# Silu and softplus of a chunk by their own tables in one ScalarE stretch, three B products on GpSimd at units 3, 5, 7

## The chip, the cores and the metric

One Trainium2 chip, all 8 cores, each with 4 of the 32 images. The metric is the device time in microseconds of the slowest core. The engines named here are TensorE (PE), VectorE (DVE), ScalarE (ACT), GpSimd (POOL) and SyncE (SP), which issues all DMAs. Each engine runs its own queue in order and waits on semaphores.

## The reference, cut to what matters

Four layers follow each other on x of 32 x 32 x 56 x 56: a 3x3 convolution with a softmax mixture (L0), a Mamba block (L1), a depthwise 5x5 convolution (L2), and four sweeps of 1D convolutions over lines (L3). The change lies in L1, of which this is the core (two groups of channels share the weights):

```python
xc = conv(xi)                                  # 4 taps, per channel
u = silu(xc + conv_b)
x_dbl = u @ W_x.T
dt = softplus(x_dbl[..., :dt_rank] @ W_dt.T + b_dt)
Bs, Cs = x_dbl[..., dt_rank:dt_rank + 16], x_dbl[..., dt_rank + 16:]
A = -exp(A_log)
def step(h, (dt_t, B_t, C_t, u_t)):
    h = exp(dt_t[..., None] * A) * h + (dt_t * u_t)[..., None] * B_t[:, None, :]
    return h, einsum('bdn,bn->bd', h, C_t)
y = scan(step) + u * D_skip
out = (y * silu(z)) @ W_out.T
```

## The kernel before

`conv_programs` (L0) runs first, `part_spatial` (L2's end and L3) last. Between them `scan_programs` cuts a core's work into J = 28 chunks of T = 448 positions (image q = j % 4, stretch c = j // 4) and each chunk into 8 units (4 groups of states x 2 halves of the channels). All orders are written out by hand, one Python loop `for j, for u` for each engine. For a unit:

- ScalarE `decay` (L1061) makes exp(dt * A) into one of two pairs of PSUM banks: two ACTIVATEs. It waits until the scan two units back is done (L1058). `put_in` (L1045) copies the carried state into column 0 of the unit's input.
- The B row is spread over the partitions by a matmul into the one bank BK (`spread_b`, L864), so these go one at a time: each waits until the reader of the one before is done, in the order of `SPREAD_ORDER`. The product of B with dt*u is made by VectorE straight from BK (`times_b`, L1171), or, for the units of `POOL_UNITS` (1, 4, 7), by GpSimd (L1256) from a copy that ScalarE makes (`copy_b`, L1033). It lands in one of `DB_SLOTS` = 5 buffers.
- VectorE `scan` (L1185) runs the recurrence, in the order: `times_b(gu+1)`, at u = 2 `gate(j-1)` (L1158), `scan(gu)`, then `between.vector`.
- GpSimd `times_c` (L716) multiplies with C, one unit behind; TensorE `add_states` (L878) sums two units; `skip_d` (L869), `out_proj` (L849) and ScalarE `out_copy` (L1023) end the chunk.

What a chunk needs first is made two or three chunks ahead: `uz` (L802, L807) projects into banks 0 and 1; silu is made from exponentials and logarithms of one table set: ScalarE exp (L940), VectorE 1 + e with a clamp (`silu_denominators`, L1150), ScalarE ln (L947) and exp (L954), VectorE the product (`silu`, L1139). `dt_proj` (L814) gives softplus its input: ScalarE relu, abs, exp, two roundings, ln (L962, L964, L970, L976, L982, L988), GpSimd three sums (L1220, L1227, L1236), then `dtu` (L1243). SP stores dt and dt*u and spreads them by DMA (L755, L768). `bc_proj` (L823, L825) gives B and C; B goes into three bf16 parts (`b_upper` L1003, `minus_upper` L832, `b_middle` L1009, `minus_middle` L839, `b_lower` L1015), C goes to DRAM and back (`c_copy` L995, L736, L748). On every wait for banks 0 and 1, `uz` and `between` rely on s_silu, s_ab and the like.

Class `Between` puts other work into a chunk: for q = 0 the norm of the next stretch, q = 1 the projection of the last one (with `scale`, `add` and `stats` on VectorE), q = 2 and 3 rows of the depthwise convolution (`tensor_rows`, L1493, 15 matmuls in `D_SLOTS` = 4 parts at u = 2 to 5, copied by `scalar_rows` L1519 at u = 5). `tensor_done` waits for it before `uz(j+3)` at u = 6. The TensorE loop is

```python
for n, unit in SPREAD_AT.get(u, ()): spread_b(...)  # 0: unit 4, 2; 2: unit 7; 6, 7: the next chunk's 0, 1
if u == 0: dt_proj(j + 2)
if u == 2: bc_proj(j + 1); spread_b(j * UNITS_M + 5); out_proj(j - 1)
if u == 3: skip_d(j); spread_b(j * UNITS_M + 6)
if u == 4: minus_upper(j + 1); add_states(j * NG)
if u == 5: add_states(j * NG + 1); minus_middle(j + 1)
```

Of the kernel before, what the change touches and what calls it, by code (L numbers as in the profile page):

```python
# [455 lines left out]
DB_SLOTS = 5  # L456
# [15 lines left out]
ARENA = HS_PAD * (UNITS_M + 2) + T1 * DG * (UNITS_M + DB_SLOTS) + T * (DG * 4 - 2 + 4 * QUADS + C_SLOTS * HALF_UNITS + 4 + XS_SLOTS + U_SLOTS + Z_SLOTS)  # L472

def scan_programs(nc, I, M, arena, early, bank, pairs, XH, XM, ksel, beta, s_xh, s_silu, s_om, s_ab, s_bc, between):
# [55 lines left out]
    TEMPS = M.sb("TEMPS", [P, 6, T])  # L531
    XR, EE, VV, YG = (TEMPS[:, i, :] for i in range(4))
    ER, LL = EE, VV
    SE = TEMPS[:, 4:6, :]
# [255 lines left out]
    def tensor(pe):  # L790
        def uz(k):
# [140 lines left out]
    def scalar(act):  # L932
        def silu_exp(k):

            if k >= J:
# [20 lines left out]
        def dt_raw(k):
            if k >= J:
                return
            act.wait_ge(s_dtp, k + 1)  # L960
# [1208 lines left out]
```

## Time and profile before

| | us |
|---|---|
| median of 2 runs | 1126.96 (1126.11 to 1127.82) |
| the profiled execution | 1120.91 |
| its span, slowest core (core 2) | 1119.0 |
| spans of the other cores | 1112.4 to 1118.5 |
| first scan starts, last ends (core 2) | 154.3, 859.9 |
| busy over the span: PE, DVE, ACT, POOL | 865.8, 800.2, 773.2, 699.6 |
| mean granted TensorE clock (share of full) | 0.846 |

The profiled time is the span and about 2 us around it. Busy time is the union of an engine's instructions; the idle time before an instruction is put down to what ended it.

### The profile page before, as it was taken

The numbers are of one execution on the slowest core, as the hardware profiler recorded it, in microseconds if no ns is written. First come the engines' busy times: TensorE is split into PE (matmuls) and PEld (weight loads), VectorE is DVE, ScalarE is ACT, GpSimd is POOL, SyncE is SP. The second block draws the span as 40 slices with busy tenths as digits, with TensorE's granted clock in tenths as the row PEclk, the third lists the DMA queues.
The fourth block names the chain that finished last, engine by engine and source line by source line (L and its number), as shares of the span: only waits on it lengthen the run. The fifth ranks groups of instructions, "written<-read, shape, count | busy, mean of one in ns | idle before, by whom it ended". The sixth has DMA issues, their size and how long they took to land. (4 is left out here: it accounts for less than half of the span.)

```text
span 1119.0 us, 19358 instructions; the slowest of 8 cores (1112.4 to 1119.0 us)
## 1 busy us (share of the span) xinstructions
PE 865.8 (77%) x6733; PEld 356.1 (32%) x6733; DVE 800.2 (72%) x914; ACT 773.2 (69%) x1766; POOL 699.6 (63%) x494
## 2 busy tenths in 40 slices
PE   0999757766678777877866777777678889999995
PEld 0443211211122122222211222222122357767773
DVE  4253169899988999999999999999997732222222
ACT  1247678788877887787788778878853187654275
POOL 5100159899988999999899899999986200000001
PEclk9999857678777788888878888788878889999998
DMA  7800197778877678877878878877781100000001
GB/s 166 171 1 1 46 204 176 180 160 189 183 155 175 159 179 173 177 174 166 176 173 180 189 159 179 191 173 160 162 180 25 25 2 2 3 2 3 3 3 59
DMA packets 45364, 136.60 MB, mean 122 GB/s; under 512 B 12792, under 2 KB 18802, under 8 KB 45010
## 3 DMA queue, kind: packets, MB, share of 16 engines
q1 hardware_dynamic: 45266, 135.36, 54.2%
q8 instruction: 53, 0.87, 0.3%
q14 instruction: 45, 0.37, 0.1%
HBM read 107.81 MB, written 16.11 MB: 111 GB/s over the span
## 5 line engine op out<-in xcount | busy, mean ns | idle before, releaser
L1185 DVE TENSOR_TENSOR_SCAN a_arena<-k_pair,a_arena 128x898 f32<-128x898 f32 x224 | 448.7, 2017 | 18.4 <-ACT k_pair L1061 11.9
L716 POOL TENSOR_TENSOR a_arena<-a_arena 128x896 f32<-128x896 f32 x223 | 393.2, 1779 | 24.5 <-PE k_bank L878 16.2
L1061 ACT ACTIVATE k_pair<-a_arena,a_a_neg 128x448 f32<-128x448 f32 x448 | 265.2, 625 | 11.8 <-DVE a_arena L1185 10.7
L864 PE MATMUL k_bank<-a_B,a_sel 96*128 96x448 bf16 x224 | 100.6, 449 | 133.7 <-ACT a_BS L1033 89.6
L1171 DVE TENSOR_TENSOR a_arena<-k_bank,a_arena 128x896 f32<-128x896 f32 x140 | 150.7, 1077 | 20.8 <-PE k_bank L864 13.2
L1256 POOL TENSOR_TENSOR a_arena<-a_BS,a_arena 128x896 f32<-128x896 f32 x84 | 149.5, 1780 | 3.2 <-PE k_bank L878 2.3
L878 PE MATMUL k_bank<-a_arena,k_ksel 128*32 128x448 f32 x896 | 132.2, 672 | 24.4 <-POOL a_arena L716 22.8
L1812 POOL TENSOR_TENSOR d_OUT<-d_OUT,d_X3BC 128x896 f32<-128x896 f32 x3 | 6.3, 2086 | 220.8 <-ACT d_OUT L1946 220.8
L864 PEld LDWEIGHTS k_bank<-a_B,a_sel 96*128 96x128 bf16 x224 | 22.6, 101 | 289.3 <-ACT a_BS L1033 155.4
L1819 PE MATMUL k_bank<-d_warm 128*128 128x448 bf16 (+1 forms) x266 | 91.7, 374 | 0.0
L247 PE MATMUL k_bank<-a_arena 96*128 96x448 f32 x168 | 69.4, 569 | 28.8 <-DMA a_arena<-a_arena 28.8
L1493 PE MATMUL k_bank<-k_X,k_w_d 64*64 64x208 f32 (+7 forms) x414 | 89.8, 398 | 0.0
L312 ACT ACTIVATE k_X<-a_XH 32x112 f32<-32x112 f32 x112 | 45.3, 404 | 56.3 <-DVE a_XH L357 53.8
L2020 DVE TENSOR_TENSOR d_ROWS_T<-k_pair,d_ROWS_T 128x56 f32<-128x56 f32 x109 | 23.6, 217 | 77.2 <-PE k_pair L1870 77.2
L2020 DVE TENSOR_TENSOR d_COLS_T<-k_pair,d_COLS_T 128x56 f32<-128x56 f32 x109 | 23.6, 217 | 76.8 <-PE k_pair L1870 76.8
L1831 PE MATMUL k_pair<-d_BIASED,d_eye 128*64 128x56 f32 x872 | 63.4, 224 | 1.4 <-ACT d_BIASED L1919 1.4
L1033 ACT ACTIVATE a_BS<-k_bank 128x448 f32<-128x448 f32 x84 | 44.8, 533 | 26.7 <-PE k_bank L864 26.7
L1870 PE MATMUL k_pair<-d_COLS_T,d_wr 128*64 128x52 f32 (+1 forms) x1308 | 60.9, 228 | 0.0
L1870 PE MATMUL k_pair<-d_ROWS_T,d_wr 128*64 128x52 f32 (+1 forms) x1308 | 60.9, 228 | 0.0
L1493 PEld LDWEIGHTS k_bank<-k_X,k_w_d 64*64 64x64 f32 (+1 forms) x414 | 39.3, 161 | 54.4 <-issue 53.7
L352 DVE TENSOR_TENSOR a_arena<-k_bank,a_arena 128x448 f32<-128x448 f32 x28 | 17.4, 624 | 52.8 <-PE k_bank L247 52.8
L814 PE MATMUL k_bank<-a_arena,a_w_dtp 128*128 128x448 f32 x56 | 49.6, 988 | 6.6 <-DVE a_arena L1139 6.5
(196 smaller groups left out, 1459.8 us busy)
## 6 DMA issues: line engine op xcount, KB each, us to landing
a_arena<-c_scratch SPq DMA_DIRECT2D x224, 224.0 KB, 5.8
a_arena<-dd_scratch SPq DMA_DIRECT2D x108, 448.0 KB, 7.8
dd_scratch<-a_arena SPq DMA_DIRECT2D x28, 448.0 KB, 4.1
a_arena<-a_XH SPq DMA_DIRECT2D x112, 56.0 KB, 6.7
a_arena<-a_arena SPq DMA_DIRECT2D x12, 232.0 KB, 11.5
a_arena<-a_arena SPq DMA_DIRECT2D x12, 174.0 KB, 14.9
a_arena<-dd_scratch SPq DMA_DIRECT2D x8, 224.0 KB, 5.1
a_arena<-cw_scratch SPq DMA_DIRECT2D x4, 392.0 KB, 6.3
```

The costliest lines, as they stand in the source:

```text
L247: ins = nc.tensor.matmul(CV[u % 3][:, 0:CHW], wconv[:, kw, :], stv[:, i, c * ROWS:(c + 1) * ROWS, kw:kw + W], start=(kw == 0), stop=(kw == 2))
L716: eng.tensor_tensor(HC[:, gu % 4, :, :], CS[:, g % C_SLOTS, gu % HALF_UNITS, :].unsqueeze(1).to_broadcast([P, DG, T]), HS[:, gu % UNITS_M, ...
L864: nc.tensor.matmul(BK[:, 0:T], sel[:, u, :], B3[:, k % 2, :], start=True, stop=True).then_inc(s_bsp, 1)
L878: ins = nc.tensor.matmul(Y[C * q:C * (q + 1), 0:T], ssum[:, :], HC[:, gu % 4, q % DG, :], start=False, stop=(pair % NG == NG - 1))
L1061: ins = nc.scalar.activation(decays(gu, dg), DDB[:, k % 2, br * DG + dg, 0, :], ACT.Exp, scale=a_neg[:, a:a + 1])
L1171: nc.vector.tensor_tensor(DB[:, gu % DB_SLOTS, :, 1:], BK[:, 0:T].unsqueeze(1).to_broadcast([P, DG, T]), DDB[:, k % 2, br * DG:(br + 1) * ...
L1185: nc.vector.tensor_tensor_scan(h, pairs[gu % 2][:, DA_AT:DA_AT + DG * T1], b, 0.0, ALU.mult, ALU.add).then_inc(s_scan, 1)
L1256: nc.gpsimd.tensor_tensor(DB[:, gu % DB_SLOTS, :, 1:], row.unsqueeze(1).to_broadcast([P, DG, T]), DDB[:, k % 2, br * DG:(br + 1) * DG, 1, ...
L1493: ins = nc.tensor.matmul(to[:, :, w0 * B:w1 * B], w_d[src, t, dst], rhs[:, :, (w0 + band) * B:(w1 + band) * B], start=(n == 0), stop=(n == ...
L1819: nc.tensor.matmul(IDLE[:, 0:width], warm[:, 0:P], warm[:, 0:width], start=True, stop=True)
L1831: nc.tensor.matmul(CV[n % 2][m0:m0 + HALF_M, 0:STEP], eye[:, m0:m0 + HALF_M], BIASED[:, p % 2, at:at + STEP], start=True, stop=False)
L1870: ins = nc.tensor.matmul(CV[n % 2][m0:m0 + HALF_M, lo * B:hi * B], w, buf[:, at + (lo + band) * B:at + (hi + band) * B], start=False, stop ...
```

## The change

`softplus(k)`: loads the set softplus and makes dt from bank 0. `exp_set` loads natural_log_exp_and_others again. All three stand at u = 0, for chunk j + 2, ahead of `decay(at + 1)`. The ladders of exponentials, the two VectorE steps and the three GpSimd sums go away; `dtu` moves to u = 3, with DD doubled.
- GpSimd's B products are those of units 3, 5, 7, made at u = 1, 3, 5. The order of spreads is 0, 1, 2, 3, 5, 4, 7, 6. `DB_SLOTS` is 6, and `put_in` serves two units at a time.
- TensorE: `bc_proj` moves from u = 2 to u = 0, behind `dt_proj`; `minus_upper` to u = 2 (so do `c_copy` and `b_upper`, to u = 1); `Between`'s matmuls begin at u = 3, with the depthwise rows in 3 parts.

```diff
-DB_SLOTS = 5
+DB_SLOTS = 6
-POOL_FIRST, POOL_EVERY, POOL_N = 1, 3, 3
+POOL_FIRST, POOL_EVERY, POOL_N = 3, 2, 3
-POOL_AT = {2: (0, POOL_UNITS[1]), 4: (0, POOL_UNITS[2]), 7: (1, POOL_UNITS[0])}
-SPREAD_ORDER = (0, 1, 4, 2, 3, 7, 5, 6)
+POOL_AT = {1: (0, POOL_UNITS[0]), 3: (0, POOL_UNITS[1]), 5: (0, POOL_UNITS[2])}
+SPREAD_ORDER = (0, 1, 2, 3, 5, 4, 7, 6)
...
@@ tensor
+        spread_b(0)
         dt_proj(1)
+        spread_b(1)
         uz(2)
-        spread_b(0)
-        spread_b(1)
...
                 if u == 0:
                     dt_proj(j + 2)
+                    bc_proj(j + 1)
+                    spread_b(at + 2)
+                if u == 1:
+                    if j > 0:
+                        add_states(j * NG - 1)
+                    spread_b(at + 3)
+                if u == 2:
+                    minus_upper(j + 1)
+                    spread_b(at + 5)
+                    out_proj(j - 1)
+                if u == 3:
+                    spread_b(at + 4)
+                    between.tensor(pe, j, u)
+                    spread_b(at + 7)
+                    skip_d(j)
+                if u == 4:
+                    add_states(j * NG)
+                    between.tensor(pe, j, u)
+                    spread_b(at + 6)
+                if u == 5:
+                    minus_middle(j + 1)
+                    add_states(j * NG + 1)
+                    between.tensor(pe, j, u)
+                if u == 6:
+                    spread_b(at + UNITS_M)
                     between.tensor_done(pe, j)
                     uz(j + 3)
                 if u == 7:
                     add_states(j * NG + 2)
+                    spread_b(at + UNITS_M + 1)
...
@@ scalar
+        def silus(k):
+            ge(act, s_sum, NG * (k - U_SLOTS) + 1)
+            ge(act, s_yg, k - Z_SLOTS + 1)
+            act.wait_ge(s_uz, 2 * k + 1)
+            nc.scalar.preload_act_table_set(SILU_SET)
+            nc.scalar.activation(U[:, k % U_SLOTS, :], UZ[0][:, 0:T], ACT.Silu, bias=conv_bias[:, 0:1]).then_inc(s_silu, 1)
+            act.wait_ge(s_uz, 2 * k + 2)
+            nc.scalar.activation(SZ[:, k % Z_SLOTS, :], UZ[1][:, 0:T], ACT.Silu, bias=vcol[:, 1:2]).then_inc(s_silu, 1)
+        def softplus(k):
+            nc.scalar.preload_act_table_set(SOFTPLUS_SET)
             act.wait_ge(s_dtp, k + 1)
+            ge(act, s_dst, 16 * (k - 1))
+            nc.scalar.activation(DD[:, k % 2, 0, :], DTP[:, 0:T], ACT.Softplus, bias=b_dt[:, 0:1]).then_inc(s_dt, 1)
...
         for j in range(J):
+            at = j * UNITS_M
             for u in range(UNITS_M):
                 if u == 0:
+                    silus(j + 2)
+                    softplus(j + 2)
+                    exp_set(j + 2)
+                if u % 2 == 1:
+                    put_in(at + u + 1)
+                decay(at + u + 1)
                 if u == 1:
+                    copy_b(at + 3)
                     c_copy(j + 1)
                     b_upper(j + 1)
+                if u == 2:
+                    copy_b(at + 5)
                 if u == 3:
                     out_copy(j - 1)
                 if u == 4:
+                    copy_b(at + 7)
                     b_middle(j + 1)
                 if u == 5:
                     b_lower(j + 1)
                 between.scalar(act, j, u)
...
@@ vector
-                if u < 2:
-                    silu(j + 2, u)
-                if u == 7:
-                    silu_denominators(j + 3)
...
@@ gpsimd
-                if u == 5:
-                    sp_rest(j + 2)
-                if u == 7:
-                    log_full(j + 2)
-                    dt_sum(j + 2)
+                if u == 3:
                     dtu(j + 2)
...
-D_SLOTS = 4
+D_SLOTS = 3
...
@@ Between.tensor
-            if u == 2:
-                pe.wait_ge(s_ab, min(j + 3, CHUNKS))
+            if u == 3:
+                pe.wait_ge(s_dt, min(j + 3, CHUNKS))
-            if q >= 2 and c >= 1 and 2 <= u < 2 + D_SLOTS:
+            if q >= 2 and c >= 1 and 3 <= u < 3 + D_SLOTS:
```

The first two chunks go by the same functions ahead of the loop; there the three loads end with one `exp_set(0)`. For the last two values of j nothing is left to make ahead, and the stretch falls away.

## Rows read from the trace of the kernel before

**Rows 1.** Windows: stretch, length, busy of PE, PEld, DVE, ACT, POOL, clock, DMA
```profile
0.00:154.34 154.34, 106.06 (x324) 46.24 (x324) 54.56 (x116) 69.88 (x156) 28.13 (x28) 0.92 0.40 89
154.34:859.87 705.53, 524.57 (x2514) 154.27 (x2514) 664.68 (x509) 561.10 (x1247) 657.11 (x460) 0.79 0.77 170
```

**Rows 2.** Windows of four chunks in a row, q = 0, 1, 2, 3 of c = 3
```profile
460.41:484.84 24.43, 17.74 (x82) 4.81 (x82) 23.92 (x20) 21.85 (x48) 24.20 (x18) 0.86 0.78 172
484.84:510.44 25.60, 18.66 (x81) 5.05 (x81) 25.46 (x24) 21.33 (x47) 25.16 (x19) 0.80 0.81 180
510.44:535.24 24.80, 19.50 (x104) 6.27 (x104) 23.39 (x19) 19.65 (x45) 22.23 (x16) 0.86 0.80 174
535.24:561.08 25.84, 20.34 (x105) 6.41 (x105) 23.63 (x18) 20.08 (x46) 23.90 (x18) 0.87 0.79 169
```

**Rows 3.** Groups by line: busy us, mean ns, idle before and its end
```profile
L1150 DVE SCALAR_TENSOR_TENSOR a_TEMPS<-a_TEMPS,k_bank 128x896 f32<-128x896 f32 x28 | 29.9, 1066 | 19.7 <-ACT a_TEMPS L940 19.7
...
L716 POOL TENSOR_TENSOR a_arena<-a_arena 128x896 f32<-128x896 f32 x223 | 393.2, 1779 | 24.5 <-PE k_bank L878 16.2 <-DVE a_arena L1185 6.8 <-issue 0.2
```

**Rows 4.** VectorE in order of time (start, us) in chunk q = 3 of rows 2
```profile
541.45 0.66 DVE L1139 SCALAR_TENSOR_TENSOR a_arena<-k_bank,a_vcol,a_TEMPS 128x448 f32<-128x448 f32 x1
542.03 1.08 DVE L1171 TENSOR_TENSOR a_arena<-k_bank,a_arena 128x896 f32<-128x896 f32 x1
543.02 0.62 DVE L1158 TENSOR_TENSOR a_TEMPS<-k_bank,a_arena 128x448 f32<-128x448 f32 x1
543.56 3.94 DVE L1185 TENSOR_TENSOR_SCAN a_arena<-k_pair,a_arena 128x898 f32<-128x898 f32 x2
...
556.80 1.09 DVE L1171 TENSOR_TENSOR a_arena<-k_bank,a_arena 128x896 f32<-128x896 f32 x1 [1.13 <-PE k_bank L864]
```

**Rows 5.** ScalarE in order of time: the one table load, then chunk q = 3
```profile
3.73 1.28 ACT L290 ACT_TABLE_LOAD   x1 [3.73 <-POOL a_XH L216]
5.03 0.39 ACT L292 ACTIVATE a_arena<-a_arena 56x224 f32<-56x224 f32 x1
...
540.28 0.62 ACT L962 ACTIVATE a_TEMPS<-k_bank,a_b_dt 128x448 f32<-128x448 f32 x1
540.79 0.62 ACT L964 ACTIVATE a_TEMPS<-k_bank,a_b_dt 128x448 f32<-128x448 f32 x1
...
552.43 1.18 ACT L1061 ACTIVATE k_pair<-a_arena,a_a_neg 128x448 f32<-128x448 f32 x2
```

**Rows 6.** TensorE in order of time, same chunk
```profile
537.93 1.86 PE L814 MATMUL k_bank<-a_arena,a_w_dtp 128*128 128x448 f32 x2
...
543.65 0.96 PE L823 MATMUL k_bank<-a_arena,a_w_bc 128*32 128x448 f32 x2
...
545.08 0.36 PE L864 MATMUL k_bank<-a_B,a_sel 96*128 96x448 bf16 x1
...
548.16 1.02 PE L869 MATMUL k_bank<-a_arena,a_diag_d 128*128 128x448 f32 x2 [0.73 <-ACT k_XM L1023]
...
549.30 1.64 PE L1493 MATMUL k_bank<-k_X,k_w_d 64*64 64x208 f32 x8
...
553.62 0.96 PE L878 MATMUL k_bank<-a_arena,k_ksel 128*32 128x448 f32 x8
```

**Rows 7.** ScalarE, then VectorE in order of time ahead of the loop
```profile
123.40 0.63 ACT L940 ACTIVATE a_TEMPS<-k_bank,a_minus_bias 128x448 f32<-128x448 f32 x1
...
152.12 1.19 ACT L1061 ACTIVATE k_pair<-a_arena,a_a_neg 128x448 f32<-128x448 f32 x2
...
154.34 2.03 DVE L1185 TENSOR_TENSOR_SCAN a_arena<-k_pair,a_arena 128x898 f32<-128x898 f32 x1
...
159.03 2.02 DVE L1185 TENSOR_TENSOR_SCAN a_arena<-k_pair,a_arena 128x898 f32<-128x898 f32 x1
```

**Rows 8.** DMA issues of the page: KB each, median us from issue to landing
```profile
dd_scratch<-a_arena SPq DMA_DIRECT2D x28, 448.0 KB, 4.1
...
a_arena<-dd_scratch SPq DMA_DIRECT2D x8, 224.0 KB, 5.1
```

More of the change, by code:

```diff
@@ L526, in scan_programs @@
     CS = arena.cut(C_SLOTS, HALF_UNITS, T)
-    DD = arena.cut(2, T)
+    DD = arena.cut(2, 2, T)
     XS = arena.cut(XS_SLOTS, T)
@@ L530, in scan_programs @@
     SZ = arena.cut(Z_SLOTS, T)
[L531 to L534, printed above, removed]
+    YG = M.sb("YG", [P, T])[:, :]
     B3 = M.sb("B3", [PARTS_P, 2, T], BF16)
@@ L796, in uz @@
             ge(pe, s_silu, 2 * k)
-            ge(pe, s_ab, k)
+            ge(pe, s_dt, k)
             ge(pe, s_bc, 1 if k == 1 else k - 1)
@@ L856, in spread_b @@
             k, u = gu // UNITS_M, gu % UNITS_M
-            if u == 0:
+            first = u == SPREAD_ORDER[0]
+            if first:
                 pe.wait_ge(s_lo, k + 1)
@@ L862, in spread_b @@
             else:
-                ge(pe, s_db, N_VECTOR * k + (VECTOR_UNITS.index(before) + 1 if u else 0))
+                ge(pe, s_db, N_VECTOR * k + (0 if first else VECTOR_UNITS.index(before) + 1))
             nc.tensor.matmul(BK[:, 0:T], sel[:, u, :], B3[:, k % 2, :], start=True, stop=True).then_inc(s_bsp, 1)
@@ L984, in sp_log, with exp_set @@
-        def sp_log(k):
-            if k >= J:
-                return
-            act.wait_ge(s_er, k + 1)
-            nc.scalar.activation(LL, VV, ACT.Ln, scale=-1.0, bias=1.0).then_inc(s_ll, 1)
+            nc.scalar.preload_act_table_set(SOFTPLUS_SET)
+            act.wait_ge(s_dtp, k + 1)
+            ge(act, s_dst, 16 * (k - 1))
+            nc.scalar.activation(DD[:, k % 2, 0, :], DTP[:, 0:T], ACT.Softplus, bias=b_dt[:, 0:1]).then_inc(s_dt, 1)
+        def exp_set(k):
+            if k < J:
+                nc.scalar.preload_act_table_set(EXP_SET)
@@ L1190, in vector @@
                 nc.vector.memset(t[:, at:at + 1], 0.0).then_inc(s_da0, 1)
-        silu_denominators(0)
-        silu(0, 0)
-        silu(0, 1)
-        silu_denominators(1)
-        silu(1, 0)
-        silu(1, 1)
-        silu_denominators(2)
         times_b(0)
@@ L1263, in keep @@
             pool.wait_ge(s_scan, k * UNITS_M + (half + 1) * HALF_UNITS)
-            ge(pool, s_in, k * UNITS_M + (half + 1) * HALF_UNITS)
+            ge(pool, s_in, (k * UNITS_M + (half + 1) * HALF_UNITS) // 2)
             units = slice(half * HALF_UNITS, (half + 1) * HALF_UNITS)
@@ L1525, with __init__ @@
 class Between:
-    def __init__(self, norm, s_xh, projection, depthwise, s_ab):
+    def __init__(self, norm, s_xh, projection, depthwise, s_dt):
         n_center, n_variance, n_again, n_square, n_deviation, n_scale = norm
@@ L1607, in part_scans @@
     n_sync, n_tensor, n_vector, n_gpsimd = norm_weights(nc, I, L, early, bank, center, beta, projection.w_c, projection.bias_p)
-    s_ab = L.sem("minus_abs_ready")
+    s_dt = L.sem("dt_ready")
     s_bc = L.sem("bc_ready")
-    between = Between(input_norm, s_xh, projection, depthwise, s_ab)
+    between = Between(input_norm, s_xh, projection, depthwise, s_dt)
     setup, scans = scan_programs(nc, I, L, Arena(arena), early, bank, pairs, XH, XM, ksel, beta, s_xh, s_silu, s_om,
-                                s_ab, s_bc, between)
+                                s_dt, s_bc, between)
     w_sync, w_tensor, w_scalar, w_vector, w_gpsimd = setup
```

200 lines of the change are left out of this document (24 added, 176 removed).

## The prediction, on record before the result

> **What bounds the kernel now.** I read first the windows, to split the span: 154.3 us ahead of the first scan, 705.5 us of scan loop, 259 us behind it [rows 1]. The change touches the loop and the last part of the first stretch. In the loop VectorE is busy 664.7 of 705.5 us (94%), GpSimd 657.1, ScalarE 561.1, TensorE 524.6 at a granted clock of 0.79 [rows 1]. Chunk by chunk, VectorE is busy 23.9 of 24.4 us and 25.5 of 25.6 in q = 0 and 1, but 23.6 of 25.8 in q = 3 [rows 2]: the first two are VectorE's, the last two also wait. The group of four takes 100.7 us. Then I read the engines in order of time, for the pitch at which each instruction follows the one before, and for who releases whom. In q = 3 VectorE waits 1.13 us for a spread that stands in TensorE's queue behind the last depthwise part [rows 4]. So VectorE is the bound, by a small margin over GpSimd, and one TensorE chain already shows.
>
> **What goes away.** VectorE loses L1150 (29.9 us in 28, 1.07 each [rows 3]; its pitch in the queue is about 1.0) and two L1139, of pitch 542.03 - 541.45 = 0.58 [rows 4]: 1.0 + 2 x 0.58 = 2.2 us a chunk. The loop's 664.7 / 28 = 23.7 us a chunk become 21.6. GpSimd loses three sums and ScalarE ten ACTIVATEs; ScalarE is no bound (561 of 705), GpSimd no longer one. If nothing else waited, that would be 28 x 2.2 = 61 us plus the 41 us of idle time at most.
>
> **What comes in: one closed stretch on ScalarE.** A load costs 1.28 and the next ACTIVATE starts 0.02 behind it [rows 5]. An ACTIVATE of 448 columns from PSUM with a bias takes 0.62, pitch 0.52 [rows 5]; I take that for Silu and Softplus. Stretch: 1.28 + 0.53 + 0.63 + 1.30 + 0.63 + 1.30 = 5.7 us, in which no decay is made. A page of the Trainium skill, ScalarE: Activation LUTs, section What ACT_TABLE_LOAD costs, adds a drain of about 1.38 us to a load of 1.283 (2.66 together). The load of rows 5 agrees with the 1.283 and shows no drain behind it; by 2.66 the stretch would be 4.1 us longer.
>
> **One chunk by hand**, t = 0 where VectorE starts its product for unit 1. Pitches: scan S 1.93 (two in 3.94), product T 0.98, gate 0.54 [rows 4]; decay 1.19 (pitch 1.10) [rows 5]; GpSimd 1.75 for the product with C [rows 3] and for its B product, of the same shape.
> 1. S(6) of the chunk before ends at -2.8 (S(7) and T(0) follow it). decay(0) waits for it and ends at -1.6. The stretch runs to 4.15, decay(1) to 5.35. VectorE would want S(1) at T(1) + S(0) + T(2) = 3.9; it gets it at 5.4. **Stall 1.5.** TensorE in the meantime: dt_proj from 0.4 (silu), 0.9 to 1.9 us, hidden behind the second silu and load; bc_proj, now ahead of spread(2) in the queue, from 543.65 to 545.08, 1.4 to 1.7 us; spread(2) 0.36 [rows 6]: done at 3.3 to 4.6, T(2) done by 5.4 at the latest. Hidden, but only just: at the low level of the clock bc_proj would end at 5.5 and S(1) start at 6.9.
> 2. decay(2) ends at 6.5, copy(3) at 7.0, c_copy and b_upper at 8.1. GpSimd starts B(3) at 7.0 and has then no hole until C(6) ends at 24.0 (B(3), C(1), C(2), dtu 1.1, B(5), C(3), C(4), B(7), C(5), C(6)). TensorE has nothing from 4.8 to 8.15: minus_upper stands ahead of spread(5) and waits for b_upper.
> 3. Gate and S(2) run from 7.3 to 9.8. copy(5) ends at 9.75, spread(4) at 10.15. **Stall 0.4** at T(4). S(3), S(4) to 15.1.
> 4. T(6) needs spread(6), last in TensorE's queue behind part 1 (1.64 for 8 records of 10, so 2.0), spread(7), skip_d 0.9, add_states 0.9, part 2 (2.0) [rows 6]: 16.4. **Stall 1.4** in q = 2, 3. With the norm or the projection between, of 1.0 each, spread(6) is done at 15.3: 0.3.
> 5. S(5), S(6), T(0), S(7). Part 3 ends at 20, its copy 20.4, decay(7) 21.6, in time.
>
> Sum: 8 x 1.93 + 5 x 0.98 + 0.54 = 20.9, + 1.5 + 0.4 + 1.4 = **24.2** for q = 3; with some latencies of 0.05, 24.4. q = 0: 20.9 + 1.5 + 0.4 + 0.3 and, for the norm's scaling, 0.6 and a wait of 0.5: 24.2. q = 1: two steps more and the statistics, 26.0. The statistics stand behind S(7), while ScalarE is in its stretch already; so q = 2 behind it waits 1.1 less: 23.4. Group: 98.0 against 100.7. An empty chunk (c = 0 and 6, three of them) can't go below 23.6, where GpSimd's C(5) has ended, add_states and spread(1) follow, and T(1) starts. All 28: 6 x (24.2 + 26.0 + 23.4 + 24.4) = 588, + 3 x 23.6 + 25 (the sums of c = 0) = 684. The last two chunks have no stretch and the last no T(0): -4. In the first, uz(2) stands behind T(0): S(1) starts 7.4 behind S(0), not 4.4: +3. **683.**
>
> **The clock.** TensorE's rows show both levels: 1.86 for dt_proj and 1.02 for a product of the same size 10 us later [rows 6], so 1.2 and 2.4 GHz, and 0.79 over the loop [rows 1]. Before, the slow time lies where TensorE has little to do, and the dense part (from bc_proj on) is fast. In the new order 3.3 us of nothing lie right ahead of the dense part, of which some 6.5 us decide T(6). Bounds: 0 if all is fast; at the loop's mean clock 6.5 / 0.79 - 6.5 = 1.7 a chunk; all slow, over 5. As rows of the dense part were fast I take a quarter of 1.7, 0.4 a chunk, 26 x 0.4 = **+10**. Loop: 693 against 705.5, **-12**.
>
> **Ahead of the loop.** Before, from the first exponential to the first decay it takes 152.12 - 123.40 = 28.7 us of ladders, twice [rows 7]. After: 123.4 + 1.28 + 0.53 + 0.63 + 1.3 + 0.62 = 127.8; C and the three parts of B end at 131.3 (bc_proj 127.2 to 128.8, then three ACTIVATEs with a product between); uz(1) 2 us more, 133.3; the second stretch 6.2 with a wait for its second half, 139.5; decay(0) 140.7. dt is stored and spread by then: 129.0 + 4.1 + 5.1 = 138.2 [rows 8]. First scan at 140.8, not 154.3: **-13.5**.
>
> DMA moves the same bytes; dt leaves at u = 3, C one unit earlier. Nothing of it is late: dd is read a chunk later. Behind the loop nothing changes.
>
> **Sum:** -12 - 13.5 = -25.5. Against the profiled execution 1120.9 - 25.5 = 1095.4. That one was 6 us below the median of the runs, so 1126.96 - 25.5 = **1101.5**.
>
> **The rivals.**
> - *TensorE's dense part falls to the low level in most chunks.* For it: the hole from 4.8 to 8.15 and the waits at -1. Against: before, rows of this part are fast, with a denser lead. At 1.2 to 2 us a chunk the loop gains nothing back: at 1.6, 683 + 42 = 725, so +19.5 - 13.5: 1133. It ends slower by over 2% only from 2.25 a chunk on, where a third of the part is slow: 1150 and over. 0.22 for within 2%, 0.09 for slower.
> - *A switch costs more than its load.* At one load's length more for each, 3 x 1.28 = 3.85 a chunk, straight on S(1): 26 x 3.85 = +100, 1202, slower. Rows 5 speak against it (0.02 behind the load). It decides from 0.7 a load. 0.07. By the skill's 1.38 (the same page) it would be 26 x 4.1 = 107.
> - *VectorE stays the bound*: the stall of 1.5 and the one of 1.4 are hidden, as more of the queue has slack than I gave it, or the order lets T(2) and S(1) slip under each other. Then some 23.0 a chunk: 28 x (25.2 - 23.0) + 13.5 = 75 less, 1052. GpSimd's 20.6 allows it, the chain at 23.6 speaks against it. 0.06.
> - *A new wait I did not see* (a B product of GpSimd late, C late from DRAM) takes the loop's gain back, and only the start is won: 1127 - 13.5 = 1113. 0.06, within 2%.
>
> **How the numbers follow.** My forecast holds 0.50, of which 0.38 falls under 1104.4 and 0.12 above. Faster by over 2% (about what a measurement of this kernel can tell from no change): 0.38 + 0.06 = 0.44; within 2%: 0.12 + 0.22 + 0.06 = 0.40; slower: 0.09 + 0.07 = 0.16. Range: below, clock term 0 and the first stall half hidden, -10 - 13: 1078; above, the clock rival, 1146.
>
> **What would show it.** After: first scan near 141; period of S(0) near 24.5; VectorE idle before L1185 for a decay about 1.5 us a chunk (the stretch), before the product for unit 6 for a spread; load rows of 1.28 with an ACTIVATE right behind; granted clock of the loop. I am wrong if the loads' pitch is over 1.4, if dt_proj and bc_proj push T(2) past decay(1), if depthwise rows of L1493 take twice 1.64, or if GpSimd has holes beyond the one before B(3).

## The result, and the profile after

The changed kernel takes **1160.63 us** (median, 1158.72 to 1172.95) against 1126.96 (1120.58 to 1134.15) for the kernel before, measured beside it: ratio **1.033** (95% interval 1.029 to 1.037), slower. The ratios and the medians of the experiments leave out the executions in which the cores of one die ran longer at a lower granted clock than the others; 1126.96 is the median of all. The forecast was 1101.5, the upper end 1146. The profiled execution takes 1160.66, its span on core 6 is 1158.9.

The windows of the changed kernel (core 6), with the columns of [rows 1]: first the scan loop, then the four chunks of c = 3, which answer to [rows 2].

```profile
147.87:897.60 749.73, 535.04 (x2504) 171.35 (x2509) 612.59 (x432) 548.32 (x980) 664.02 (x381) 0.80 0.71 161
470.12:496.52 26.40, 17.25 (x83) 5.15 (x81) 22.03 (x17) 21.40 (x39) 22.91 (x15) 0.87 0.75 168
496.52:525.37 28.85, 20.46 (x87) 6.23 (x89) 23.57 (x22) 21.91 (x38) 25.52 (x15) 0.76 0.74 159
525.37:553.92 28.55, 23.05 (x109) 7.90 (x105) 21.44 (x15) 19.69 (x36) 24.32 (x16) 0.76 0.74 171
553.92:578.93 25.01, 19.17 (x105) 6.95 (x97) 21.30 (x15) 18.63 (x36) 22.05 (x13) 0.86 0.67 153
```

The first scan starts 6.5 us earlier than on the slowest core before, and the loop takes 749.7 us, 44 more than before. VectorE lost 1.9 us of work a chunk (664.7 to 612.6), where 2.2 were forecast. ScalarE lost a little. GpSimd lost three sums a chunk (3 x 1.14 x 28 = 96 us by the rows of before) and yet its busy time *rose* from 657.1 to 664.0. That is the line to stop at, and the profile's groups by line say where it comes from:

```profile
L695 POOL TENSOR_TENSOR a_arena<-a_arena 128x896 f32<-128x896 f32 x223 | 462.8, 2088 | 52.9 <-DVE a_arena L1089 42.4
L1089 DVE TENSOR_TENSOR_SCAN a_arena<-k_pair,a_arena 128x898 f32<-128x898 f32 x224 | 447.8, 2016 | 21.3 <-ACT k_pair L1014 19.3
L1075 DVE TENSOR_TENSOR a_arena<-k_bank,a_arena 128x896 f32<-128x896 f32 x140 | 151.6, 1083 | 108.2 <-PE k_bank L844 70.7
L1128 POOL TENSOR_TENSOR a_arena<-a_BS,a_arena 128x896 f32<-128x896 f32 x84 | 174.8, 2080 | 39.5 <-issue 37.6
L858 PE MATMUL k_bank<-a_arena,k_ksel 128*32 128x448 f32 x896 | 130.3, 659 | 74.7 <-POOL a_arena L695 74.7
L1673 POOL TENSOR_TENSOR d_OUT<-d_OUT,d_X3BC 128x896 f32<-128x896 f32 x3 | 6.3, 2084 | 221.3 <-ACT d_OUT L1807 221.3
```

L695 is L716 of [rows 3]: the same operation, the same shape, the same count, 1.779 us before and **2.088** now. The B product (L1128) does the same, 2.080. Neither line's source was changed. Eleven such products a chunk are 11 x 0.31 = 3.4 us more. L858 is `add_states`: TensorE waits 74.7 us for GpSimd's products ahead of it, 22.8 before.

GpSimd in order of time in the chunk at 553.92 (q = 3) shows the queue that follows. As in the prediction, S(n) is the scan and T(n) VectorE's product for unit n; B(n) and C(n) are GpSimd's B product and its product with C:

```profile
558.96 2.07 POOL L1128 TENSOR_TENSOR a_arena<-a_BS,a_arena 128x896 f32<-128x896 f32 x1 [0.85 <-issue]
560.99 4.14 POOL L695 TENSOR_TENSOR a_arena<-a_arena 128x896 f32<-128x896 f32 x2
565.09 1.14 POOL L1115 TENSOR_TENSOR a_arena<-a_arena 128x448 f32<-128x448 f32 x1
566.18 2.10 POOL L1128 TENSOR_TENSOR a_arena<-a_BS,a_arena 128x896 f32<-128x896 f32 x1
568.21 2.10 POOL L695 TENSOR_TENSOR a_arena<-a_arena 128x896 f32<-128x896 f32 x1
...
570.39 2.11 POOL L695 TENSOR_TENSOR a_arena<-a_arena 128x896 f32<-128x896 f32 x1
572.44 2.10 POOL L1128 TENSOR_TENSOR a_arena<-a_BS,a_arena 128x896 f32<-128x896 f32 x1
574.47 6.20 POOL L695 TENSOR_TENSOR a_arena<-a_arena 128x896 f32<-128x896 f32 x3
```

From B(3) to C(6) it has no hole, as the chunk by hand said, but that takes from 558.96 to 578.6 (two thirds of the last row's 6.20), 19.6 us where the forecast had 17.0. `dtu` (L1115, 448 columns) is unchanged at 1.14. So it is not GpSimd as a whole that got slower, nor does the time vary with what VectorE does meanwhile: the 223 products of L695 lie between 2.061 and 2.114 us.

Where was a warning? In the profile of before itself. Besides L716 at 1779 ns, it has L1812, three GpSimd products of the same shape from other tensors, at 2086 ns (L1673 above, 2084, is its twin):

```profile
L1256 POOL TENSOR_TENSOR a_arena<-a_BS,a_arena 128x896 f32<-128x896 f32 x84 | 149.5, 1780 | 3.2 <-PE k_bank L878 2.3 <-ACT a_BS L1033 0.9
L1812 POOL TENSOR_TENSOR d_OUT<-d_OUT,d_X3BC 128x896 f32<-128x896 f32 x3 | 6.3, 2086 | 220.8 <-ACT d_OUT L1946 220.8
```

One shape with two durations was there to be read.

### The profile page after: what moved, and what is told of

The parts are those of the page before. It is cut to its first block and busy times, and to the rows that moved or that the text cites. A ratio compares the mean times of both kernels' runs of the same rounds, so it can differ in the third digit from the quotient of the medians.

```text
span 1158.9 us, 18652 instructions; the slowest of 8 cores (1146.5 to 1158.9 us)
## 1 busy us (share of the span) xinstructions
PE 876.4 (76%) x6726; PEld 373.6 (32%) x6733; DVE 744.0 (64%) x827; ACT 757.9 (65%) x1485; POOL 701.5 (61%) x410
## 5 line engine op out<-in xcount | busy, mean ns | idle before, releaser
L695 POOL TENSOR_TENSOR a_arena<-a_arena 128x896 f32<-128x896 f32 x223 | 462.8, 2088 | 52.9 <-DVE a_arena L1089 42.4
L1128 POOL TENSOR_TENSOR a_arena<-a_BS,a_arena 128x896 f32<-128x896 f32 x84 | 174.8, 2080 | 39.5 <-issue 37.6
L858 PE MATMUL k_bank<-a_arena,k_ksel 128*32 128x448 f32 x896 | 130.3, 659 | 74.7 <-POOL a_arena L695 74.7
L1673 POOL TENSOR_TENSOR d_OUT<-d_OUT,d_X3BC 128x896 f32<-128x896 f32 x3 | 6.3, 2084 | 221.3 <-ACT d_OUT L1807 221.3
L1354 PE MATMUL k_bank<-k_X,k_w_d 64*64 64x208 f32 (+7 forms) x414 | 97.8, 440 | 0.0
L811 PE MATMUL k_bank<-a_B,a_minus_eye 32*32 32x448 bf16 x28 | 13.2, 472 | 82.3 <-ACT a_B L955 82.3
L1354 PEld LDWEIGHTS k_bank<-k_X,k_w_d 64*64 64x64 f32 (+1 forms) x414 | 47.3, 184 | 59.2 <-issue 56.1
L858 PEld LDWEIGHTS k_bank<-a_arena,k_ksel 128*32 128x32 f32 x896 | 18.9, 116 | 138.0 <-POOL a_arena L695 106.8
L247 PEld LDWEIGHTS k_bank<-a_arena 96*128 96x128 f32 x168 | 33.3, 203 | 65.9 <-issue 60.5
```

The costliest lines, as they stand in the source:

```text
L247: ins = nc.tensor.matmul(CV[u % 3][:, 0:CHW], wconv[:, kw, :], stv[:, i, c * ROWS:(c + 1) * ROWS, kw:kw + W], start=(kw == 0), stop=(kw == 2))
L695: eng.tensor_tensor(HC[:, gu % 4, :, :], CS[:, g % C_SLOTS, gu % HALF_UNITS, :].unsqueeze(1).to_broadcast([P, DG, T]), HS[:, gu % UNITS_M, ...
L858: ins = nc.tensor.matmul(Y[C * q:C * (q + 1), 0:T], ssum[:, :], HC[:, gu % 4, q % DG, :], start=False, stop=(pair % NG == NG - 1))
L1128: nc.gpsimd.tensor_tensor(DB[:, gu % DB_SLOTS, :, 1:], row.unsqueeze(1).to_broadcast([P, DG, T]), DDB[:, k % 2, br * DG:(br + 1) * DG, 1, ...
L1354: ins = nc.tensor.matmul(to[:, :, w0 * B:w1 * B], w_d[src, t, dst], rhs[:, :, (w0 + band) * B:(w1 + band) * B], start=(n == 0), stop=(n == ...
```

## Experiments: the GpSimd product

**Theory P (placement).** `DB_SLOTS` 5 to 6 puts one buffer more, of 898 floats or 3592 bytes, ahead of DDB (dt and dt*u, spread) and of C's buffers in the arena: from word 15278 to 16176, and from 22446 to 23344. 3592 is 224 x 16 + 8: they went from 8 bytes past a 16-byte boundary onto one. These positions are worked out from the layout code, with each tensor (the arena, BS) taken to start on a boundary itself; no view prints an address. **Rival:** contention, by the new order of work, or a schedule that is slow by itself.

after_pad24 moves DDB and what lies behind it by 24 bytes (6 words, as below) in the changed kernel; before_pad8 moves it by 8 (2 words) in the kernel before. after_pad4 and after_pad12 have 1 and 3 words, after_cs24 has the 6 words behind DDB, so that C's buffers move and DDB stays.

```diff
-ARENA = HS_PAD * (UNITS_M + 2) + T1 * DG * (UNITS_M + DB_SLOTS) + ...
+ARENA = HS_PAD * (UNITS_M + 2) + 6 + T1 * DG * (UNITS_M + DB_SLOTS) + ...
+    arena.at += 6
     DDB = arena.cut(2, QUADS, 2 * T).rearrange("p k q (a t) -> p k q a t", a=2)
```

> The changed kernel with 24 bytes of nothing ahead of DDB in the arena. With the sixth DB slot (898 elements, 3592 bytes more) DDB and CS, inputs of both GpSimd products, begin on a 32-byte boundary; before they began 24 bytes behind one, and with the pad they do so again. Theory P (placement): the GpSimd products of 128x896 go back from 2.08 to 1.78 us, 11 of them a chunk are 3.3 us less, and the time falls from 1160 to 1100 to 1125. Theory C (contention or the new schedule makes GpSimd slow): they stay at 2.08 and the time at 1160. Theory T (the PE queue and its clock set the loop, GpSimd does not): 1.78 again but the time falls by less than 10 us.

> The kernel before with 8 bytes of nothing ahead of DDB: DDB and CS then begin on a 32-byte boundary, nothing else is changed. Theory P: its GpSimd products go from 1.78 to 2.08 us; GpSimd's 23.5 us of a chunk become 26.8, more than the period of 25.2, so the loop grows by 1.6 to 2.5 us a chunk, 1170 to 1200 us in all. Theory C and T: no change, 1127 us, products at 1.78.

> The changed kernel with the 24 bytes between DDB and CS: only CS moves, DDB stays on a 32-byte boundary. Theory P, each product by its own inputs: the product with C (inputs CS and HS) at 1.78, the B product (inputs BS and DDB) at 2.08; 8 of 11 are short, so about 2.4 us a chunk less GpSimd time, 1110 to 1140 us. If the arena as a whole mattered, both would be short or both long.

> The changed kernel with 4 bytes of nothing ahead of DDB. If what matters is that an input begins on a boundary of 16 bytes or more, or that two inputs stand the same way to it, 4 bytes are enough to make the products 1.78, at least one of the two; if only 8 or 24 bytes do it, they stay at 2.08.

After these four came after_pad12, whose expectation was worked out from them.

> The kernel after, with 12 bytes put ahead of DDB and C's buffers. Theory (the distance of the two inputs' starts modulo 16 bytes decides: 4 or 8 bytes fast, 0 or 12 slow, for the product with C each half by its own distance): product with C at 1.93 as with 4 bytes, but the other half slow; the B product slow at 2.08; about 1130 us. Rival (any shift off the 16-byte boundary frees the product): both at 1.78 and about 1103 us. Second rival (the boundary matters in 32 bytes, so that 4, 12 and 24 are alike): product with C 1.93 or 1.78, B product 1.78, 1103 to 1117 us.

Measured (C and B product: mean ns of the group; offset: bytes past a 16-byte boundary; loop: median of the eight cores, from the first scan's start to the last one's end; each ratio is to the kernel before as measured beside that kernel, and the 1123.5 of the first row was measured beside before_pad8, after_pad4, after_cs24 and after_pad24):

| kernel | DDB, C offset | C product | B product | loop | us | ratio |
|---|---|---|---|---|---|---|
| before | 8, 8 | 1779 | 1780 | 699.6 | 1123.5 | |
| before_pad8 | 0, 0 | 2096 | 2094 | 758.7 | 1178.1 | 1.050 (1.047 to 1.054) |
| after | 0, 0 | 2088 | 2080 | 746.6 | 1160.6 | 1.033 (1.029 to 1.037) |
| after_pad4 | 4, 4 | 1927 | 1774 | 705.7 | 1116.6 | one run |
| after_cs24 | 0, 8 | 1777 | 2090 | 706.4 | 1121.1 | one run |
| after_pad12 | 12, 12 | 1954 | 2092 | 721.1 | 1132.6 | one run |
| **after_pad24** | 8, 8 | 1776 | 1778 | 691.2 | **1103.1** | **0.986 (0.980 to 0.991)** |

Eight bytes slow the kernel before by 5.0%; 24 bytes bring the changed kernel from 3.3% slower to 1.4% faster. The order of work is the same in either pair. The groups by line of before_pad8, then of after_pad24:

```profile
L717 POOL TENSOR_TENSOR a_arena<-a_arena 128x896 f32<-128x896 f32 x223 | 463.1, 2096 | 1.4 <-DMA a_arena<-c_scratch 1.0 <-DVE a_arena L1186 0.3
```

```profile
L696 POOL TENSOR_TENSOR a_arena<-a_arena 128x896 f32<-128x896 f32 x223 | 393.7, 1776 | 71.8 <-DVE a_arena L1090 59.6
L1129 POOL TENSOR_TENSOR a_arena<-a_BS,a_arena 128x896 f32<-128x896 f32 x84 | 149.3, 1778 | 55.6 <-issue 53.7
```

In before_pad8 GpSimd's products with C wait for nothing (1.4 us in 223): it has become the bound. after_cs24 separates the two products: only the one whose input moved got fast. The rest of the change is then worth -20.4 us with fast products (1103.1 against 1123.5) and -17.5 with slow ones (1160.6 against 1178.1, which were not measured beside each other).

The rule that fits every row: what counts is the distance between the starts of the two *inputs*, modulo 16 bytes, counted from the first input to the second: 4 or 8 bytes take 1.78, 0 or 12 take 2.09. For the B product the first input is the copy BS, on a boundary, the second DDB: 0, 4, 8, 12 give 2.08, 1.77, 1.78, 2.09. In the product with C the second input is the scan's output, whose two halves start 12 and 0 bytes past a boundary; with C at 4 or 12 one half has a fast and one a slow distance, hence 1.93 and 1.95. after_pad12 was the test: 1.93 and 2.08 were expected, 1.95 and 2.09 came, and both rivals (1.78 for the B product) fell. That the halves differ inside one instruction is argued from this mean; no row shows the halves. That it is the distance, and not the place of the moved input by itself, has a control in the same runs: both inputs of `dtu` lie behind the padding and moved together, by 4, 8, 12 and 24 bytes, and it stayed at 1.13 to 1.14. L1673 fits as well: its two inputs lie at the same place in two tensors, distance 0, and it takes 2.08. BS and the scan's output were never moved.

Two statements of the Trainium skill bear on this. Its page GPSIMD Engine Reference, section Elementwise — side-by-side cycle accounting, gives a two-input `tensor_tensor` about 2.6 cycles an element and 4497 ns for 2048 elements. An estimate by that page is 896/2048 of 4497, or 1.97 us, between this case's two values and equal to neither. The Trainium skill's page SBUF — State Buffer, section SBUF: two separate sides, has VectorE and GpSimd share a port pair, which for some VectorE instructions one of the two holds for a whole instruction. The trace does not show such a wait as the cause: the products' spread is 0.05 us beside any work of VectorE, and the step went with the address alone.

## Experiments: what sets the chunk once the products are fast

The periods of S(0) in after_pad24 are 24.55, 26.24, 23.70, 24.50 us for q = 0 to 3 on core 1, settled to 0.02 for c = 3 to 5; forecast were 24.2, 26.0, 23.4, 24.4. VectorE in the chunk of q = 3 (core 1), then the ScalarE stretch at its end:

```profile
619.44 2.03 DVE L1090 TENSOR_TENSOR_SCAN a_arena<-k_pair,a_arena 128x898 f32<-128x898 f32 x1 [1.45 <-ACT k_pair L1015]
621.39 0.60 DVE L1063 TENSOR_TENSOR a_YG<-k_bank,a_arena 128x448 f32<-128x448 f32 x1
621.90 2.02 DVE L1090 TENSOR_TENSOR_SCAN a_arena<-k_pair,a_arena 128x898 f32<-128x898 f32 x1
624.76 1.09 DVE L1076 TENSOR_TENSOR a_arena<-k_bank,a_arena 128x896 f32<-128x896 f32 x1 [0.84 <-PE k_bank L845]
625.77 3.94 DVE L1090 TENSOR_TENSOR_SCAN a_arena<-k_pair,a_arena 128x898 f32<-128x898 f32 x2
630.73 1.09 DVE L1076 TENSOR_TENSOR a_arena<-k_bank,a_arena 128x896 f32<-128x896 f32 x1 [1.03 <-PE k_bank L845]
```

```profile
637.00 1.28 ACT L926 ACT_TABLE_LOAD   x1
638.30 0.63 ACT L927 ACTIVATE a_arena<-k_bank,a_conv_bias 128x448 f32<-128x448 f32 x1
638.83 0.63 ACT L929 ACTIVATE a_arena<-k_bank,a_vcol 128x448 f32<-128x448 f32 x1
639.48 1.28 ACT L934 ACT_TABLE_LOAD   x1
```

The three waits are those of steps 1, 3 and 4: 1.45 (forecast 1.5) for decay(1), 0.84 (0.4) at T(4), 1.03 (1.4) at T(6). The loads have the pitch of 1.30 taken from [rows 5].

**Is the stretch on the path?** pad24_load4 only repeats `exp_set`'s load. That load was not in the compiled program (three groups of loads, of 28, 28 and 27, as in after_pad24), so the run is a repeat of after_pad24 and tells how well a time repeats: 1105.3 against 1103.1, loop 691.1 against 691.2.

```diff
+                nc.scalar.preload_act_table_set(EXP_SET)
                 nc.scalar.preload_act_table_set(EXP_SET)
```

> after_pad24 with a second load of the exponential set in each stretch: ScalarE's stretch 5.7 + 1.28 = 7.0 us. If the stretch sets S(1), as step 1 of the chunk by hand has it, each of the 26 chunks with a stretch gets 1.28 longer: 1103 + 26 x 1.28 = 1136, and two more loads ahead of the loop: 1139. It may be 5 to 8 us less in chunks where TensorE's holes take it up. Rival (T(2) or GpSimd sets S(1), the stretch is hidden): no change, 1103 to 1106. Rival (a load carries a drain of its own): over 1150, and the pitch of the two loads in a row above 1.30.

pad24_back loads another set in between:

```diff
+                nc.scalar.preload_act_table_set(SILU_SET)
                 nc.scalar.preload_act_table_set(EXP_SET)
```

> after_pad24 with one more table load in each stretch that is kept: the silu set, loaded behind softplus and ahead of the exponential set, so 5.7 + 1.28 = 7.0 us without a decay. In after_pad24 VectorE waits 1.46 us for decay(1) ahead of S(1), and copy(3), b_upper and spread(5) stand behind it, so all of the chunk moves: 26 x 1.28 = 33, and two ahead of the loop: 1103 + 36 = 1139. A little less where the wait at S(0) of the next chunk takes it up: 1132 to 1139. Rival (VectorE's product T(2) or GpSimd sets S(1) as well, so that a part is hidden): under 1125. Rival (a switch has a drain beside its load): over 1160.

pad24_back: **1140.8** (1138.1 to 1143.8), ratio 1.015 (1.009 to 1.021), where 1139 was expected. The loop grew by 729.1 - 691.2 = 37.9. The loads of the new group (the second line) are 34.6 in all, and the 26 of them in the loop 33.4:

```profile
L941 ACT ACT_TABLE_LOAD x27 | 34.6, 1283 | 0.5
L942 ACT ACT_TABLE_LOAD x27 | 34.6, 1283 | 0.1
```

The stretch is on the path with its full length. The periods of q = 0 and 1 grew by 1.30 and 1.29, one load each, so there a load costs what its row says. Those of q = 2 and 3 grew by 1.79 and 2.42. In q = 3 on core 1, TensorE's hole ahead of `minus_upper` is 5.14 us instead of 3.85, the first depthwise part behind it takes 2.54 instead of 1.80, and S(5) comes 5.17 instead of 4.04 behind S(4): beside the load, that chunk pays for TensorE's low clock. The Trainium skill's page ScalarE: Activation LUTs, section What ACT_TABLE_LOAD costs, has a drain of about 1.38 us with each switch, 2.66 with the load; an estimate by that page is 26 x 2.66 = 69 us for the loop. The 37.9 measured does not agree with it, nor do the 1.30 and 1.29.

**The two waits on TensorE.** Three edits of order and two with idle products, all on after_pad24. pad24_minus_late:

```diff
                 if u == 2:
-                    minus_upper(j + 1)
                     spread_b(at + 5)
                     out_proj(j - 1)
+                    minus_upper(j + 1)
```

> after_pad24 with minus_upper behind spread(5) and out_proj behind add_states' place of u = 2, so that TensorE's wait for b_upper (91.5 us in 28, 3.3 each) stands no longer ahead of spread(5). By the chunk by hand T(4) waits for copy(5), which comes at 9.75 because decay(3) and not the spread is ahead of it: then 0 to -0.4 a chunk, 1092 to 1103. Rival (spread(5) sets it, late behind the hole): the whole gap at T(4) goes, 0.4 a chunk and more, 1090 or below. Rival (minus_upper is now late for b_middle and b_lower, and the next chunk's spreads with it): slower, 1110.

pad24_spread6:

```diff
                     add_states(j * NG)
+                    spread_b(at + 6)
                     between.tensor(pe, j, u)
-                    spread_b(at + 6)
```

> after_pad24 with spread(6) ahead of the second part of Between's matmuls. Step 4 of the chunk by hand says that T(6) waits 1.4 us in q = 2 and 3 for a spread behind part 2: the part of 2.0 goes from ahead of it, the stall becomes some 0.3, 12 chunks x 1.1 = -13, and the norm's and the projection's chunks lose 0.3: 1086 to 1092. Rival (another reader of the bank BK, or T(5)'s product, sets it: the spread has to wait for its turn anyway): no change, 1101 to 1104. Rival (Between's part is late now, and with it scalar_rows and decay(7)): +0.5 a chunk in q = 2 and 3, 1109.

pad24_copy5, TensorE and then ScalarE:

```diff
                 if u == 2:
-                    minus_upper(j + 1)
                     spread_b(at + 5)
-                    out_proj(j - 1)
+                    minus_upper(j + 1)
                 if u == 3:
                     spread_b(at + 4)
+                    out_proj(j - 1)
...
                     b_upper(j + 1)
-                if u == 2:
                     copy_b(at + 5)
```

> after_pad24 with copy(5) ahead of decay(3), spread(5) ahead of minus_upper, and spread(4) ahead of out_proj, so that spread(4) needs neither decay(3) nor out_proj. Theory (copy(5) behind decay(3), then TensorE's queue, make T(4)'s wait of 0.84): it goes, 26 x 0.84 = -22, less what T(6) and decay(7) give back (0.3 to 0.5 a chunk, as they stand behind out_proj and part 1): 1088 to 1097. Rival (as where minus_upper alone was moved: TensorE's short waits keep the clock low for longer, part 1 takes 2.5 for 1.8): the gain at T(4) is lost at T(6), 1103 to 1120.

pad24_warm (pad24_both is pad24_copy5 with 12 such products ahead of spread(5)):

```diff
                 if u == 2:
+                    if j + 2 < J:
+                        pe.wait_ge(s_dt, j + 3)
+                        keep_warm(14, UZ[0])
                     minus_upper(j + 1)
```

> after_pad24 with 14 idle bf16 products of 128x512 in TensorE's hole ahead of minus_upper. Theory (the hole of 3.85 us lets the clock fall for the start of the dense part, where spreads take 0.56 for 0.36 and skip_d up to 1.70 for 1.02): the dense part runs fast, T(4)'s wait of 0.84 becomes 0.6, T(6)'s in q = 2 and 3 loses 1: 26 x 0.2 + 12 x 0.9 = -16, 1087 to 1095. Rival (the clock is given back elsewhere, or granted by the work done over a longer stretch): no change or slower, 1101 to 1110. Rival (the idle products delay minus_upper): +0.3 a chunk, 1111.

> The orders of pad24_copy5 and 12 idle products ahead of spread(5), so that TensorE is busy from spread(3) to spread(5). If the clock is what takes the gain of the orders back, this keeps it: T(4) without a wait, T(6) with 0.3 at most, 26 x 0.84 + 12 x 0.9 = -33, 1070 to 1085. If the orders lose by something else, it is as pad24_copy5; if idle products cost more than they bring, above both.

| kernel | T(4) wait | S(4) to S(5), q = 3 | periods of q = 2, 3 | clock | loop | us |
|---|---|---|---|---|---|---|
| after_pad24 | 0.84 | 4.23 | 23.70, 24.50 | 0.84 in the loop | 691.2 | 1103.1 |
| pad24_minus_late | 0.59 | 4.91 | 24.98, 26.12 | 0.860 (core 5) | 705.2 | 1117.5 |
| pad24_spread6 | 0.84 | 3.33 | 23.63, 25.42 | 0.876 | 694.9 | 1107.4 |
| pad24_copy5 | 0 | 5.48 | 23.91, 26.02 | 0.873 | 695.6 | 1107.3 |
| pad24_warm | 0.39 | 3.88 | 22.76, 24.38 | 0.92 in the loop | 688.2 | 1102.2 |
| pad24_both | 0 | 4.74 | 22.76, 24.39 | 0.930 | 688.1 | 1102.8 |

The scan-to-scan gaps are means on core 1, the waits those of one settled chunk, the periods medians over the cores and c = 3 to 5; without a wait S(4) to S(5) is 2.9. Clocks are of core 1 but for one; those without "in the loop" are of the whole span (after_pad24 0.875 to 0.883). The ratios to before are 0.997 (0.993 to 1.001), 0.986, 0.984, 0.983 (0.975 to 0.991) and 0.981 (0.975 to 0.986) for the five edits in the order of the table, beside 0.986 (0.980 to 0.991) for after_pad24: only pad24_minus_late differs from it clearly, and gives nearly the whole gain back. The forecasts of a gain (1092 to 1103, 1086 to 1092, 1088 to 1097, 1087 to 1095, 1070 to 1085) all missed.

- Every wait that was taken away came back at the next station. pad24_copy5 clears T(4), and T(6) waits 2.0 to 3.5 instead of 1.0. pad24_spread6 brings T(6) to 0.3, then S(7) comes 0.9 later behind S(6), for decay(7), which is queued behind the copy of the depthwise rows. The waits lie along one path, and are not terms that each can be saved.
- pad24_minus_late lost where TensorE's clock stayed low for longer. TensorE in its chunk at 741 us (core 5), then the same chunk of after_pad24:

```profile
740.49 0.59 PE L829 MATMUL k_bank<-a_YG,a_w_out 128*32 128x112 f32 x8 [0.53 <-DVE a_YG L1063]
...
742.38 0.55 PE L845 MATMUL k_bank<-a_B,a_sel 96*128 96x448 bf16 x1 [0.41 <-ACT a_BS L986]
742.73 2.53 PE L1355 MATMUL k_bank<-k_X,k_w_d 128*128 128x224 f32 x10
745.19 0.56 PE L845 MATMUL k_bank<-a_B,a_sel 96*128 96x448 bf16 x1
745.54 1.70 PE L850 MATMUL k_bank<-a_arena,a_diag_d 128*128 128x448 f32 x2
```

```profile
727.63 0.55 PE L845 MATMUL k_bank<-a_B,a_sel 96*128 96x448 bf16 x1
727.97 1.80 PE L1355 MATMUL k_bank<-k_X,k_w_d 128*128 128x224 f32 x10
729.71 0.36 PE L845 MATMUL k_bank<-a_B,a_sel 96*128 96x448 bf16 x1
729.91 0.92 PE L850 MATMUL k_bank<-a_arena,a_diag_d 128*128 128x448 f32 x2
```

The small waits of 0.53 and 0.41 come where after_pad24 has TensorE busy without a break; the clock rises later, part 1 takes 2.53 for 1.80 and `skip_d` 1.70 for 0.92. That these waits are what keeps it low is argued from the two traces; no edit isolates it.
- pad24_warm puts TensorE at 0.92 over the loop, and the loop gains 3.0 us of 691. None of that is in the settled chunks: for c = 3 to 5 the periods of q = 2 and 3 fall by 0.94 and 0.12, those of q = 0 and 1 rise by 0.56 and 0.75, and the four come to 99.2 for 99.0. The first four chunks (c = 0) fall from 100.3 to 95.5. In q = 3 GpSimd (core 1) is then what `add_states` waits for ahead of part 3:

```profile
626.42 1.78 POOL L1132 TENSOR_TENSOR a_arena<-a_BS,a_arena 128x896 f32<-128x896 f32 x1 [2.94 <-issue]
...
634.45 1.79 POOL L696 TENSOR_TENSOR a_arena<-a_arena 128x896 f32<-128x896 f32 x1
```

```profile
636.29 0.96 PE L859 MATMUL k_bank<-a_arena,k_ksel 128*32 128x448 f32 x8 [0.80 <-POOL a_arena L696]
637.18 2.21 PE L1358 MATMUL k_bank<-k_X,k_w_d 64*64 64x208 f32 x10
```

```profile
639.43 0.36 ACT L1384 ACTIVATE k_XM<-k_bank 128x224 f32<-128x224 f32 x1 [2.71 <-PE k_bank L1358]
639.68 1.19 ACT L1018 ACTIVATE k_pair<-a_arena,a_a_neg 128x448 f32<-128x448 f32 x2
```

These rows close a loop that lets no chunk of q = 3 be shorter: B(3), C(1), C(2), `dtu`, B(5), C(3) on GpSimd from 626.42 to 636.24 (9.8), `add_states` and part 3 to 639.39 (3.2), its copy, decay(7), decay(0) to 642.09 (2.7), the stretch (5.7), decay(1), decay(2) and the copy for the next B(3) (3.0): 24.4, and the measured period is 24.38. In after_pad24 `add_states` does not wait there, TensorE's queue ends last instead, and the period is 24.50: the two ways are 0.1 apart. That would explain why neither the clock nor TensorE's order paid in these chunks. The loop over GpSimd holds five of the products that the new placement slows, 5 x 0.31 = 1.6 us. This loop is read from the traces, not isolated by an edit of its own; what pad24_back shows is that its ScalarE part is on it. In the kernel as changed GpSimd's work of a chunk (20.4 + 3.4 = 23.8 us) leaves only 0.7 us of a period of 24.5, less than the hole of 2.94 ahead of B(3) (first row of GpSimd above), in which the order has nothing for it; its four periods for c = 3 to 5 come to 108.6, 27.2 a chunk.

## Why the prediction was wrong, point by point

1. **The step that failed**: "GpSimd 1.75 for the product with C [rows 3] and for its B product, of the same shape." The change moves an input of either product by 3592 bytes, and they take 2.09 and 2.08. `DB_SLOTS` 5 to 6 was treated as free: an edit that only moves memory got no line in the working. It is worth 1160.6 - 1103.1 = 57.5 us, two kernels that were not measured beside each other; in the loop it is 746.6 - 691.2 = 55.4. None of the rivals had it; the nearest, a new wait not seen, had 0.06 and was bounded by the loop's gain, though nothing bounded it there. The range's upper end, 1146, came from the clock rival and missed it too.
2. **The chunk by hand held** once that size is put right by 24 bytes: 98.99 for the group of four against 98.0. Its three waits of q = 3 were right in place; T(4)'s was 0.84 for 0.4 (spread(4) at the low clock, 0.56 for 0.36), T(6)'s 1.03 for 1.4 in the chunk shown. GpSimd has two more holes than the one before B(3), 0.85 and 1.00 us ahead of C(7) and C(0), where it waits for the scan; the prediction had named that as a sign of being wrong. Loop 691.2 against 693, the whole 1103.1 against 1101.5.
3. **The closeness is partly luck.** The clock term of +10 is not borne out: with the clock at 0.92 the loop is 3.0 us shorter, and the settled chunks are no shorter at all. It covered for a sum of 683 that was 8 too low. Where the stretch was lengthened (pad24_back) a cost of the clock does show, 1.1 us in the chunks of q = 3. And -12 for the loop was taken against core 2 of [rows 1], 705.5, the slowest; the median core was at 699.6, so the loop's real gain is 8.4. The range's lower end has a slip too: half of the first stall is 26 x 0.75 = 19.5, not 13. It plays no part here.
4. **Ahead of the loop**: first scan at 147.5 in the median core for 157.1 before, -9.6 (after_pad24 -11.6), for the forecast -13.5. From ScalarE's first instruction of this part to the first scan it took 30.9 before, 17.4 were forecast (140.8 - 123.4), and it takes 20.8 (median core). The last stop was the stored and spread dt, priced at 4.1 + 5.1 [rows 8]. VectorE, core 6 of the changed kernel:

```profile
142.55 1.09 DVE L1075 TENSOR_TENSOR a_arena<-k_bank,a_arena 128x896 f32<-128x896 f32 x1 [20.76 <-DMA a_arena<-dd_scratch]
146.86 1.09 DVE L1075 TENSOR_TENSOR a_arena<-k_bank,a_arena 128x896 f32<-128x896 f32 x1 [3.22 <-DMA a_arena<-dd_scratch]
147.87 2.02 DVE L1089 TENSOR_TENSOR_SCAN a_arena<-k_pair,a_arena 128x898 f32<-128x898 f32 x1
```

   The first product comes in time (15.3 us behind the first load at 127.22), the one for unit 1 waits 3.2 us for the second transfer, and stands ahead of S(0) in the queue. That wait was not in the sum.
5. **The rivals.** "A switch costs more than its load": refuted by its rows (1.283, next ACTIVATE 0.02 behind) and by the chunks of q = 0 and 1 in pad24_back. "VectorE stays the bound": refuted, it waits 3.3 us in the chunk shown. The clock rival: the low level is there at the start of the dense part (0.55 for 0.36), as feared, but in after_pad24 taking it away (pad24_warm) brings 3.0 us of 691; that the loop over GpSimd hides it is read from the traces.

## What to carry to other kernels

An edit that changes the size or the number of buffers moves whatever is laid out behind it; give it a line in the sum, and compare the duration of unchanged instructions first when a result surprises. If a profile has one operation and shape at two durations, as L716 and L1812 here, find out what separates them before either is used as a price. And several waits in one chunk may be views of one closed loop over engines: taking one away pays only if the loop gets shorter.

## What the runs showed of the hardware

- GpSimd's two-input fp32 product of 128x896 takes 1.78 or 2.09 us by the distance of its inputs' starts modulo 16 bytes (4 or 8: fast; 0 or 12: slow; half of each: 1.93 to 1.95), over 223 + 84 instructions in each of seven kernels. The product of 448 columns whose two inputs moved together stayed at 1.13 to 1.14.
- A second load of the table set that is in place was dropped from the compiled program; one of another set stays and costs 1.283 us (pad24_back: 1.30 and 1.29 a chunk in q = 0 and 1). In q = 3 the period grows by 1.1 us more, with a first depthwise part of 2.54 for 1.80 behind a hole of 5.14 for 3.85.
- Idle products raise the granted clock of the loop from 0.84 to 0.92 and bring 3.0 us of 691, all of it in the first four chunks; and in pad24_both part 1 still took 2.70 us behind waits of 0.31, 0.76 and 0.21, though idle products ran ahead of them.
